# Graph attention with a residual norm: denominators gathered in one bank, turned once, and a new share of the work between the engines

## The chip, the cores and the metric

The kernel runs on the 8 cores of one Trainium2 chip, each core with its own 1024 of the 8192 rows; no data goes between cores. The metric is the device time of the slowest core, in microseconds (us). The comparison is between the kernel before and the changed one.

## The reference, cut to what matters

```python
Wh, We = x @ W, entity_embs @ W                      # (8192, 64) each
scores = (Wh @ a1)[:, None] + (We @ a2)[None, :]     # (8192, 8192), rank one before the next line
e = where(scores > 0, scores, 0.2 * scores)
e = where(adj > 0, e, -9e15)                         # adj: a sparse 0/1 matrix of int32, its diagonal 1
h = elu(softmax(e, axis=1) @ entity_embs + x)
out = layernorm(x + h)                               # over the 64 features
```

A row's output needs a numerator (the exponentials times the 64 entity features, summed over 8192 entities) and a denominator (the exponentials summed). The scores themselves are a sum of one number for the row and one for the entity. The bulk is reading the matrix adj (one eighth of it for each core), making 8192 x 1024 exponentials in each core, and multiplying them by the features.

## The kernel before, in words

Entities lie on the partitions, 127 in a tile (partition 96 is kept for a guard row), 65 tiles in all; the 1024 rows of the core lie along the free axis. A tile k goes through these steps:

- GpSimd's queue loads the tile of adj as bf16 into `mask` (line 383); VectorE turns it into a code (`find_code`, line 776).
- The 65 tiles are cut into 5 segments of 2, 11, 12, 16 and 24 tiles (`SEGMENTS`). For each segment VectorE takes the maximum of its codes (`find_largest`, line 792, `fold_largest`, line 800), TensorE turns it (line 549), VectorE makes from it one shift for each row, the guard (`make_guard`, lines 812 to 820), and TensorE and ScalarE spread it as a row (`spread_beta`, line 557; `keep_beta_row`, line 435). The guard is added to the scores either by two small products of TensorE for each tile (line 583, the first `ROW_TILES[s]` tiles of a segment) or because SyncE's queue has copied the row into partition 96 of the mask (line 360, the other tiles).
- `score(k)`: TensorE makes the scores in one of 3 slots of `z` in PSUM (line 577). For a tile "on ScalarE" (`BY_ACT`, by the share `ON_ACT[s]`), ScalarE has first written a relu there (line 412), and then makes the exponential from the slot (line 419). For the other tiles VectorE makes the exponent from the slot (line 834), and ScalarE makes the exponential in place (line 422). A relu is issued 3 uses of the slots ahead (`RELU_AHEAD`), so it goes to the slot that the exponential just before it on ScalarE has read.
- `weigh(k)`: TensorE multiplies the exponentials by the features into the bank `acc` (line 597). `add_up(k)`: TensorE sums the exponentials of a pair of tiles over the partitions into one line for each of four groups of 32 partitions of the bank `acc_den` (line 613), with a column of ones as the weights. For 7 of the 12 pairs of the last segment GpSimd's queue adds the exponentials up by DMA into 3 sums instead (lines 390 and 394), and `add_up_sums` takes these at the end (line 623).
- At the end of a segment ScalarE copies `acc` and `acc_den` out (`evict_acc`, line 442, `evict_den`, line 449), TensorE turns both by transposes (`turn_den`, line 630, `turn_acc`, line 639), and ScalarE keeps them (`keep_sums`, lines 453 and 455). `join_dens` and the other joins of VectorE bring the segments to one scale (lines 895 to 914), from 11 tiles into the last segment on. After the last tile come the last denominators, the numerator (lines 948 to 962), the elu and the layer norm.

The order on each engine is written out by hand: `USES` lists what goes through the 3 slots of `z` in turn, TensorE takes two tiles' scores and then weighs and adds up with a lag of 2 tiles, and VectorE spreads the codes and maxima of the next segment evenly between the exponents of this one.

## Time and profile before

| what | value |
|---|---|
| time, median of 3 runs | 198.13 us (197.84 to 198.24) |
| the profiled execution, its own time | 198.25 us |
| its span on the slowest core (core 4) | 196.7 us, so 1.55 us lie around it |
| spans of the 8 cores | 194.5 to 196.7 us |
| TensorE busy | 150.3 us (76%) |
| ScalarE busy | 133.2 us (68%) |
| VectorE busy | 133.0 us (68%) |
| GpSimd busy | 31.7 us (16%) |

The shares are means over stages of different kinds. In the page's 40 slices of about 4.9 us TensorE is at 9 tenths or more in nearly all from 44 us to 190 us, and nearly idle before. The DMA engines are at 9 tenths until about 113 us and then fall silent, as adj has arrived by then. A matmul in float32 shows as two records of each kind, and the ends of pipelined matmuls are modelled, so the distance between the pieces of the chain of waits is the better measure of what TensorE needs.

### The profile page before, as it was taken

To read this page: it belongs to the slowest core of one execution; us is meant where nothing else is said; L and a number is where in the kernel's file an instruction comes from. 1 tells how busy PE (TensorE), PEld (TensorE's weight loads), DVE (VectorE), ACT (ScalarE), POOL (GpSimd) and SP (SyncE) were. 2 spreads that over 40 slices of the span, in tenths; PEclk is the share of its full clock that TensorE was granted. 3 is DMA by queue.
4 is the path that set the end of the run, shared out by engine and by line. 5 is a ranking of instruction groups with operands and counts; after the bars stand their busy time and mean duration, and the time that the engine had idled before them with its cause. 6 is when DMAs were issued, how large, how long until landed. Compare 5 with 4: busy or idle time off the path is not lost.

```text
span 196.7 us, 2876 instructions; the slowest of 8 cores (194.5 to 196.7 us)
## 1 busy us (share of the span) xinstructions
PE 150.3 (76%) x789; PEld 41.7 (21%) x789; DVE 133.0 (68%) x257; ACT 133.2 (68%) x142; POOL 31.7 (16%) x49
## 2 busy tenths in 40 slices
PE   1404350259999789999999999899999989999700
PEld 0103100111232222232221322232232212322200
DVE  3287669659992799987893968734234598970493
ACT  3003224066979799886999998899799979893210
POOL 7920000000000000000000000000577834500000
...
GB/s 46 204 176 174 172 165 238 227 181 177 170 175 172 177 163 182 172 172 171 176 182 175 133 7 0 0 0 13 212 161 196 197 197 162 198 177 0 3 2 53
DMA packets 5442, 27.33 MB, mean 139 GB/s; under 512 B 856, under 2 KB 946, under 8 KB 4018
## 3 DMA queue, kind: packets, MB, share of 16 engines
...
q14 instruction: 9, 0.07, 0.2%
q10 hardware_dynamic: 144, 0.00, 0.0%
...
## 4 chain that ended last, share of the span: by engine, by line
PE 52%; DVE 12%; issue 12%; DMA 12%; ACT 9%; POOL 1%; DVEq 1%; ACTq 0%; POOLq 0%
PE acc L597 22%; PE z L577 12%; DMA mask<-adj 12%; PE acc_den L613 10%; ACT z L412 3%; PE z L583 3%; ACT probs L419 2%; DVE largest L792 2%; PE z L549 1%; DVE largest L800 1%; PE z L630 1%; DVE probs L834 1%; ACT probs L422 1%; DVE mask L776 1%; ACT beta_row L435 1%
## 5 line engine op out<-in xcount | busy, mean ns | idle before, releaser
L412 ACT ACTIVATE z<-s_row,t 128x1024 f32<-128x1024 f32 x46 | 51.3, 1114 | 8.9 <-DVE t_max L812 5.8
L597 PE MATMUL acc<-probs,ent_sb 128*64 128x512 f32 x204 | 52.7, 626 | 0.7 <-ACT probs L422 0.7
L419 ACT ACTIVATE probs<-z,t 128x1024 f32<-128x1024 f32 x38 | 41.5, 1106 | 8.3 <-PE z L577 4.3
L577 PE MATMUL z<-mask,score_weights 128*128 128x512 bf16 x130 | 38.6, 396 | 3.3 <-ACT beta_row L435 2.5
L776 DVE TENSOR_SCALAR mask<-mask,w_col 128x1024 bf16<-128x1024 bf16 x65 | 28.5, 481 | 4.8 <-DMA mask<-adj 4.3
L792 DVE TENSOR_TENSOR largest<-largest,mask 128x2048 bf16<-128x2048 bf16 (+1 forms) x24 | 28.7, 1196 | 0.3 <-DVE mask L776 0.2
L834 DVE SCALAR_TENSOR_TENSOR probs<-s_row,t_neg,z 128x1024 f32<-128x1024 f32 x13 | 16.6, 1280 | 16.9 <-PE z L577 15.4
L613 PE MATMUL acc_den<-probs,ones 128*1 128x512 f32 x188 | 25.8, 596 | 0.0
L390 POOL DMA_DIRECT2D mask<-mask x3 | 1.7, 555 | 129.3 <-ACT mask L419 127.6
L422 ACT ACTIVATE probs<-probs,t_col 128x1024 f32<-128x1024 f32 x13 | 14.9, 1143 | 6.1 <-DVE probs L834 6.1
L597 PEld LDWEIGHTS acc<-probs,ent_sb 128*64 128x64 f32 x204 | 12.2, 138 | 25.1 <-issue 24.8
L577 PEld LDWEIGHTS z<-mask,score_weights 128*128 128x128 bf16 x130 | 9.1, 98 | 34.0 <-issue 31.1
L549 PE MATMUL z<-ident_bf,largest 128*128 128x128 bf16 x40 | 3.8, 253 | 13.6 <-DVE largest L800 13.6
L597 PE MATMUL acc<-mask,ent_sb 128*64 128x512 f32 x56 | 13.9, 607 | 0.0
L834 DVE SCALAR_TENSOR_TENSOR mask<-s_row,t_neg,z 128x1024 f32<-128x1024 f32 x6 | 7.7, 1276 | 7.9 <-PE z L583 7.2
L379 POOL TENSOR_TENSOR largest<-largest,ent_sb 128x320 f32<-128x320 f32 x11 | 12.9, 1174 | 0.0
L464 ACT ACTIVATE s_row<-z 128x1024 f32<-128x1024 f32 x1 | 1.0, 1023 | 15.0 <-PE z L533 15.0
L812 DVE TENSOR_REDUCE t_max<-z 128x8 f32<-128x1024 f32 x5 | 6.1, 1225 | 5.1 <-PE z L549 5.1
L383 POOL DMA_DIRECT2D mask<-adj x17 | 9.2, 624 | 0.3 <-issue 0.3
L419 ACT ACTIVATE mask<-z,t 128x1024 f32<-128x1024 f32 x8 | 8.8, 1097 | 0.6 <-PE z L577 0.6
L583 PE MATMUL z<-beta_row,ones_bf 1*128 1x512 bf16 x40 | 8.6, 428 | 0.0
L422 ACT ACTIVATE mask<-mask,t_col 128x1024 f32<-128x1024 f32 x6 | 6.9, 1143 | 1.4 <-DVE mask L834 1.3
...
## 6 DMA issues: line engine op xcount, KB each, us to landing
...
```

What stands on the lines that cost most here:

```text
L379: nc.gpsimd.tensor_tensor(ent_parts, before, ent_sb[:, k:k + CHUNK, :], ALU.add).then_inc(ent_added, 1)
L383: pool.dma_start(mask[:, at:end, :], adj[c, :, i:i + end - at, :]).then_inc(adj_in[q], 16)
L412: nc.scalar.activation(scores(u % Z_SLOTS), s8_row[:], ACT.Relu, bias=t_8[:, k:k + 1]).then_inc(relu_made, 1)
L419: ins = nc.scalar.activation(probs_of(k), scores(slot), ACT.Exp, bias=t_2[:, k:k + 1])
L422: ins = nc.scalar.activation(probs_of(k), probs_of(k), ACT.Exp, bias=t_col[:, k:k + 1])
L577: mm = pe.matmul(z[:, slot, half], score_weights[:], mask[:, k, half_cols(half)], start=not BY_ACT[k], stop=True, skip_group_check=True)
L583: mm = pe.matmul(z[:, slot, half], ones_bf[at:at + 1, :], beta_row[at:at + 1, s % 2, :], start=False, stop=True, skip_group_check=True)
L597: mm = pe.matmul(acc[half * F:(half + 1) * F, :], ent_sb[:, k, :], probs_of(k)[:, half_cols(half)], start=(k == FIRST[s]), stop=(k == FIRS ...
L613: mm = pe.matmul(acc_den[at:at + 1, :], ones[:, 0:1], probs_of(q)[:, half_cols(half)], start=(PAIR[q] == FIRST_ADDED_UP[s]), stop=True, sk ...
L776: nc.vector.tensor_scalar(mask[:, k, :], mask[:, k, :], 0.0, w_col[:, k:k + 1], ALU.is_gt, ALU.mult).then_inc(code_made, 1)
L792: nc.vector.tensor_tensor(to, before, mask[:, first:last + 1], ALU.max).then_inc(largest_made, 1)
L834: nc.vector.scalar_tensor_tensor(out=probs_of(k), in0=s8_row[:], scalar=t_neg8[:, k:k + 1], in1=scores(Z_OF[k]), op0=ALU.max, op1=ALU.add) ...
```

## The change

- Denominators: the weights of `add_up` are no longer a column of ones but 5 columns of `pick`, of which the segment's own is one and the others zero. So each segment's sums go to a line of its own, and all 5 segments stay in the one bank to the end. The first four `evict_den`, `turn_den` and second copies of `keep_sums` go, as does the wait of a segment's first pair on the eviction. At the end one eviction and 4 products of the bank with `den_pick` (128 x 10, ones) take the place of the 4 transposes; VectorE then scales and adds all segments at once, and `join_dens` becomes one small instruction.
- Last sums: the last `acc` is evicted, turned and taken up by VectorE in two halves, in two slots.
- VectorE sums one pair of tiles each in segment 3 (tiles 37 and 38) and in segment 4 (59 and 60), 3 tiles after its exponentials (`sum_probs`); TensorE takes these two sums in `add_up_sums`, which then has 5.
- Guard rows: `ROW_TILES` goes from [2, 5, 4, 3, 6] to [4, 6, 4, 3, 2]; the first segment has only 2 tiles. So 17 tiles instead of 20 have the products of line 583.
- Shares: the tiles whose exponent VectorE makes were 1 (segment 0), 16, 19, 22 (segment 2), 28, 32, 36, 40 (segment 3) and 11 in segment 4 (43 to 63, every other one). They are 28, 32, 36, 40 and 12 in segment 4 (42 to 64, every other one).
- Places: the sums of a segment are turned one tile sooner (`SUMS_AT`), the joins begin 18 instead of 11 tiles into the last segment (tile 59 instead of 52), the entity sum comes one tile later, and the buffers of the exponentials are taken by longest unused. `CUTS` gives the same pieces as before, since 5 was a cut already.

Three kinds of lines are left out of the diff: names and semaphores, the bookkeeping of the sums, and GpSimd's loop, which issues the same as before.

```diff
@@ -22,13 +22,13 @@
 FAR = 2.0 ** 40
 NO_ENTITY = 1.0e30
 SEGMENTS = [2, 11, 12, 16, 24]
-ON_ACT = [0.36, 0.97, 0.7, 0.75, 0.52]
+ON_ACT = [0.54, 1, 0.95, 0.75, 0.49]
 LEADS = [1, 4, 6, 5]
-ROW_TILES = [2, 5, 4, 3, 6]
+ROW_TILES = [4, 6, 4, 3, 2]
 T_TILES = [0, 25]
-T_AT = [0, 17]
+T_AT = [0, 18]
 T_BLOCK = 16
-CUTS = [18, 25]
+CUTS = [5, 18, 25]
 ENT_AFTER_PIECE = [0, 2]
 BANK = 512
 Z_SLOTS = 3
@@ -37,13 +37,15 @@
 GUARD_STEPS = 4
 BETA_AT = 2
 EVICT_AT = 1
-SUMS_AT = 4
-JOIN_AT = 11
-ENT_SUM_AT = 59
+SUMS_AT = 3
+JOIN_AT = 18
+ENT_SUM_AT = 60
 LAG = 2
-ADDED_PAIRS = [0, 1, 2, 3, 4, 7, 8]
-ACCUMULATORS = 3
-LATE_PAIRS = 4
+ADDED_PAIRS = [[], [], [], [], [0, 1, 2, 3, 4, 7, 8]]
+ACCUMULATORS = [0, 0, 0, 0, 3]
+LATE_PAIRS = [0, 0, 0, 0, 4]
+SUMMED_PAIRS = [[], [], [], [6], [9]]
+SUM_LAG = 3
...
-    PAIR, SLOT, BEFORE, pairs = [], [], [], 0
+    PAIR, SLOT, BEFORE, pairs, last_in = [], [], [], 0, {}
     for s in range(S):
-        ring = RING // 2 + (LATE_PAIRS if s + 1 == S else 0)
-        for i in range(-(-SEGMENTS[s] // 2)):
-            at = (pairs + i) % (RING // 2) if s + 1 < S else (pairs + i) % ring
-            BEFORE.append(max([q for q in range(pairs + i) if SLOT_PAIR[q] == at], default=None) if pairs + i else None)
-            SLOT_PAIR = [at] if pairs + i == 0 else SLOT_PAIR + [at]
-        for i in range(SEGMENTS[s]):
-            PAIR.append(pairs + i // 2)
-            SLOT.append(SLOT_PAIR[PAIR[-1]] * 2 + i % 2)
-        pairs += -(-SEGMENTS[s] // 2)
+        for i in range(0, SEGMENTS[s], 2):
+            at = min(range(RING // 2 + LATE_PAIRS[s]), key=lambda q: last_in.get(q, -1))
+            BEFORE.append(last_in.get(at))
+            last_in[at] = pairs
+            for j in range(min(2, SEGMENTS[s] - i)):
+                PAIR.append(pairs)
+                SLOT.append(at * 2 + j)
+            pairs += 1
...
+    ADDED = [k for k in range(KT) if PAIR[k] - PAIR[FIRST[SEG[k]]] in ADDED_PAIRS[SEG[k]]]
...
+    SUMMED = [k for k in range(KT) if PAIR[k] - PAIR[FIRST[SEG[k]]] in SUMMED_PAIRS[SEG[k]]]
...
+        pick = sb_t("pick", [P, S, S])
+        den_pick = sb_t("den_pick", [P, HALVES, S])
...
-            return slice(part * CB, (part + 1) * CB)
+        def in_part(rows, part):
+
+            by_half = rows.rearrange("p (h c) f -> p h c f", h=HALVES)
+            return by_half[:, :, part * CB // 2:(part + 1) * CB // 2]
+
+        def blocks_of(part):
+            return [h * CB + c for h in range(HALVES) for c in range(part * CB // 2, (part + 1) * CB // 2)]
...
-                nc.scalar.activation(acc_sb[:], acc[:], ACT.Copy).then_inc(acc_evicted, 1)
-
-            def evict_den(s):
-
-                act.wait_ge(probs_used, PAIR[FIRST[s + 1] - 1] + 1)
-                if s > 0:
-                    act.wait_ge(sums_turned, s)
+                parts = 1 if s + 1 < S else 2
+                for part in range(parts):
+                    columns = slice(part * BANK // parts, (part + 1) * BANK // parts)
+                    nc.scalar.activation(acc_sb[:, columns], acc[:, columns], ACT.Copy).then_inc(acc_evicted, 1)
+
+            def evict_den():
+
+                act.wait_ge(probs_used, PAIR[KT - 1] + 1)
                 nc.scalar.activation(den_sb[:], acc_den[:], ACT.Copy).then_inc(den_evicted, 1)
 
             def keep_sums(s, slot):
                 act.wait_ge(sums_turned, s + 1)
                 nc.scalar.activation(num_seg[:, s].rearrange("p (h c) f -> p c h f", h=HALVES),
-                                     z[:, slot, 0].rearrange("p (c h f) -> p c h f", c=CB, h=HALVES), ACT.Copy)
-                nc.scalar.activation(den_parts[:, s].rearrange("p (c q) -> p c q", c=CB),
-                                     z[:, slot, 1].rearrange("p (c q w) -> p c q w", c=CB, q=4)[:, :, :, 0], ACT.Copy
+                                     z[:, slot, 0].rearrange("p (c h f) -> p c h f", c=CB, h=HALVES), ACT.Copy
                                      ).then_inc(sums_kept, 1)
...
-                if k in ADDED and ENDS_PAIR[k]:
+                if k in ADDED + SUMMED and ENDS_PAIR[k]:
                     mm.then_inc(probs_used, 1)
                 if k + 1 in FIRST:
                     mm.then_inc(weighed, 1)
@@ -605,39 +638,46 @@
 
                 s = SEG[k]
                 pair = [k] if SLOT[k] % 2 == 0 else [k - 1, k]
-                if pair[0] == FIRST[s] and s > 0:
-                    pe.wait_ge(den_evicted, s)
                 for q in pair:
                     for half in range(HALVES):
                         at = (SLOT[q] % 2 * HALVES + half) * P // 4
-                        mm = pe.matmul(acc_den[at:at + 1, :], ones[:, 0:1], probs_of(q)[:, half_cols(half)],
-                                       start=(PAIR[q] == FIRST_ADDED_UP[s]), stop=True, skip_group_check=True)
+                        mm = pe.matmul(acc_den[at:at + S, :], pick[:, s, :], probs_of(q)[:, half_cols(half)],
+                                       start=(PAIR[q] == 0), stop=True, skip_group_check=True)
                 mm.then_inc(probs_used, 1)
 
             def add_up_sums():
 
-                for q in range(ACCUMULATORS):
-                    pe.wait_ge(den_added[q], 16 * len(ADDED[q::ACCUMULATORS]))
+                for q, s in enumerate(SUM_SEG):
+                    if q < ADDING_SUMS:
+                        pe.wait_ge(den_added[q], 16 * TURNS[q])
+                    else:
+                        pe.wait_ge(summed, SUMS_MADE[max(k for k in SUMMED if SEG[k] == s)])
                     for half in range(HALVES):
                         at = (q % 2 * HALVES + half) * P // 4
-                        pe.matmul(acc_den[at:at + 1, :], ones[:, 0:1], p_sums[q][:, half_cols(half)],
+                        pe.matmul(acc_den[at:at + S, :], pick[:, s, :], p_sums[q][:, half_cols(half)],
                                   start=False, stop=True, skip_group_check=True)
 
-            def turn_den(s, slot):
-
-                pe.wait_ge(den_evicted, s + 1)
+            def turn_den(slot):
+
+                pe.wait_ge(den_evicted, 1)
                 for c in range(CB):
-                    mm = pe.matmul(z[:, slot, 1, c * P:(c + 1) * P], den_sb[:, c * P:(c + 1) * P], ident[:],
-                                   start=(c == 0), stop=(c == CB - 1), is_transpose=True)
-                if s + 1 == S:
-                    mm.then_inc(last_den_turned, 1)
+                    mm = pe.matmul(z[:, slot, 1, c * HALVES * S:(c + 1) * HALVES * S], den_sb[:, c * P:(c + 1) * P],
+                                   den_pick[:].rearrange("p h s -> p (h s)"), start=(c == 0), stop=(c == CB - 1))
+                mm.then_inc(last_den_turned, 1)
 
             def turn_acc(s, slot):
 
                 pe.wait_ge(acc_evicted, s + 1)
                 for c in range(CB):
+                    first_of_two = s + 1 == S and c == CB // 2
+                    if first_of_two:
+                        mm.then_inc(sums_turned, 1)
+                        pe.wait_ge(acc_evicted, s + 2)
+                        pe.wait_ge(probs_made, KT)
+                        slot = (slot + 1) % Z_SLOTS
                     mm = pe.matmul(z[:, slot, 0, c * P:(c + 1) * P], acc_sb[:, c * P:(c + 1) * P], ident[:],
-                                   start=(c == 0), stop=(c == CB - 1), is_transpose=True)
+                                   start=(c == 0 or first_of_two), stop=(c == CB - 1 or (s + 1 == S and c + 1 == CB // 2)),
+                                   is_transpose=True)
                 mm.then_inc(sums_turned, 1)
 
...
-                        if q + 1 < S:
-                            turn_den(q, slot)
...
+            nc.vector.memset(pick[:], 0.0)
...
+            nc.vector.memset(pick[:].rearrange("p a b -> p (a b)")[:, 0:S * S:S + 1], 1.0)
             nc.vector.tensor_copy(ident_bf[:], ident[:])
+            by_group = ident[:].rearrange("p (t h w) -> p t h w", t=2, h=HALVES)[:, :, :, 0:S]
+            nc.vector.tensor_tensor(den_pick[:], by_group[:, 0], by_group[:, 1], ALU.add)
...
+            def sum_probs(k):
+
+                if k == FIRST_SUMMED[SEG[k]]:
+                    return
+                dve.wait_ge(probs_made, k + 1)
+                to, before = p_sums[SUM_OF[k]], p_sums[SUM_OF[k]]
+                if PAIR[k] == PAIR[FIRST_SUMMED[SEG[k]]]:
+                    before = probs_of(k - 1)
+                elif SUMS_MADE[k] > 1:
+                    dve.wait_ge(summed, SUMS_MADE[k] - 1)
+                nc.vector.tensor_tensor(to, before, probs_of(k), ALU.add).then_inc(summed, 1)
...
-            def join_dens():
-
+            def count_no_edge():
+
+                nc.vector.tensor_scalar(den_seg[:, S], no_edge[:], float(M), None, ALU.mult)
                 dve.wait_ge(scale_made, 1)
                 dve.wait_ge(sums_kept, S - 1)
-                parts = den_parts[:].rearrange("p s (c q) -> p s c q", c=CB)
-                to = den_seg[:, 0:S - 1].rearrange("p s (h c) -> p s c h", h=HALVES)
-
-                then(nc.vector.tensor_tensor(to, parts[:, :, :, 0:HALVES], parts[:, :, :, HALVES:4], ALU.add))
-                then(nc.vector.tensor_tensor(den_seg[:, 0:S - 1], den_seg[:, 0:S - 1], scale[:, 0:S - 1], ALU.mult))
-                then(nc.vector.tensor_reduce(den[:], den_seg[:, 0:S - 1].rearrange("p s b -> p b s"), AX_X, ALU.add))
-
-                then(nc.vector.scalar_tensor_tensor(out=den[:], in0=no_edge[:], scalar=float(M), in1=den[:],
-                                                    op0=ALU.mult, op1=ALU.add))
...
+                if k - SUM_LAG in SUMMED:
+                    sum_probs(k - SUM_LAG)
...
-            then(nc.vector.tensor_reduce(den_seg[:, S - 1].rearrange("p (h c) -> p h c", h=HALVES),
-                                         z[:, last, 1].rearrange("p (c t h w) -> p h c t w", c=CB, t=2, h=HALVES)[:, :, :, :, 0],
-                                         AX_X, ALU.add))
-            then(nc.vector.tensor_tensor(den_seg[:, S - 1], den_seg[:, S - 1], scale[:, S - 1], ALU.mult))
-            then(nc.vector.tensor_tensor(den[:], den[:], den_seg[:, S - 1], ALU.add))
+            den_turned = z[:, last, 1, 0:CB * HALVES * S].rearrange("p (c h s) -> p c h s", c=CB, h=HALVES)
+            then(nc.vector.tensor_tensor(den_seg[:, 0:S].rearrange("p s (h c) -> p c h s", h=HALVES), den_turned,
+                                         scale[:].rearrange("p s (h c) -> p c h s", h=HALVES), ALU.mult))
+            then(nc.vector.tensor_reduce(den[:], den_seg[:].rearrange("p s b -> p b s"), AX_X, ALU.add))
             then(nc.vector.reciprocal(inv_den[:], den[:]))
             nc.vector.tensor_tensor(scale[:, S - 1], scale[:, S - 1], inv_den[:], ALU.mult).then_inc(tail_step, 1)
             tail_steps += 1
             dve.wait_ge(num_made, 2)
             then(nc.vector.tensor_tensor(num, num, stretch(inv_den[:]), ALU.mult))
             then(nc.vector.tensor_tensor(num, num, x_sb[:], ALU.add))
-            dve.wait_ge(sums_turned, S)
-            for b in range(RB):
-                at = b % CB * P + b // CB * F
-                ins = nc.vector.scalar_tensor_tensor(out=h[:, b, :], in0=z[:, last, 0, at:at + F], scalar=scale[:, S - 1, b:b + 1],
-                                                     in1=num[:, b, :], op0=ALU.mult, op1=ALU.add)
-                if b % CB == CB - 1:
-                    ins.then_inc(h_made, 1)
+            for part in range(2):
+                dve.wait_ge(sums_turned, S + part)
+                for b in blocks_of(part):
+                    at = b % CB * P + b // CB * F
+                    ins = nc.vector.scalar_tensor_tensor(out=h[:, b, :], in0=z[:, (last + part) % Z_SLOTS, 0, at:at + F],
+                                                         scalar=scale[:, S - 1, b:b + 1], in1=num[:, b, :],
+                                                         op0=ALU.mult, op1=ALU.add)
+                ins.then_inc(h_made, 1)
```

## Rows read from the trace of the kernel before

**Rows 1.** Busy time by stretch, the slowest core: length, each engine's busy us (instructions), clock, DMA.

```profile
43.65:73.65 30.00, 28.13 (x147) 7.33 (x147) 24.02 (x46) 25.09 (x26) 0.00 (x0) 1.00 1.01 174
73.65:102.20 28.55, 27.55 (x158) 6.91 (x156) 25.13 (x39) 24.70 (x27) 0.00 (x0) 1.00 1.03 175
102.20:136.40 34.20, 33.50 (x193) 8.79 (x191) 22.64 (x38) 31.94 (x35) 0.00 (x0) 1.00 0.31 53
136.40:179.15 42.75, 41.72 (x197) 10.83 (x198) 24.72 (x31) 38.68 (x40) 21.83 (x26) 1.00 0.81 172
```

**Rows 2.** The chain of waits, pieces of TensorE: start, us, engine, output, line.

```profile
56.29 0.59 PE z L630 x4
...
58.76 0.97 PE acc_den L613 x8
...
77.79 0.32 PE z L583 x2
...
179.76 1.27 PE acc_den L623 x10
181.05 0.41 PE acc_den L623 x2
```

**Rows 3.** Groups by line and shape: busy us, mean ns, idle before and its cause.

```profile
L449 ACT ACTIVATE den_sb<-acc_den 128x512 f32<-128x512 f32 x5 | 3.0, 597 | 3.4 <-PE acc_den L613 3.4
...
L720 DVE TENSOR_TENSOR largest<-ent_sb,wa 128x1024 f32<-128x1024 f32 x3 | 3.7, 1222 | 3.3 <-DMA ent_sb<-ent 3.2
...
L455 ACT ACTIVATE den_parts<-z 128x16 f32<-128x16 f32 x4 | 0.7, 175 | 0.0
```

**Rows 4.** Timeline, VectorE ahead of the second segment: start, us, line, operation.

```profile
28.99 1.22 DVE L792 TENSOR_TENSOR largest<-largest,mask 128x2048 bf16<-128x2048 bf16 x1
30.13 1.27 DVE L834 SCALAR_TENSOR_TENSOR probs<-s_row,t_neg,z 128x1024 f32<-128x1024 f32 x1
31.32 0.87 DVE L776 TENSOR_SCALAR mask<-mask,w_col 128x1024 bf16<-128x1024 bf16 x2
```

**Rows 5.** Timeline of segment 2: a wait of TensorE, and ScalarE late in it.

```profile
88.78 0.61 PE L549 MATMUL z<-ident_bf,largest 128*128 128x128 bf16 x8 [0.71 <-DVE largest L800]
...
97.72 1.10 ACT L412 ACTIVATE z<-s_row,t 128x1024 f32<-128x1024 f32 x1
98.85 1.11 ACT L419 ACTIVATE probs<-z,t 128x1024 f32<-128x1024 f32 x1
...
100.06 1.12 ACT L412 ACTIVATE z<-s_row,t 128x1024 f32<-128x1024 f32 x1
```

**Rows 6.** Timeline, the copying of the last segment's guard row, and the score after it.

```profile
131.83 1.47 SPq L360 DMA_DIRECT2D mask<-beta_row  x2
...
139.23 0.60 PE L577 MATMUL z<-mask,score_weights 128*128 128x512 bf16 x2
```

**Rows 7.** Timeline, a small addition of VectorE beside GpSimd, and GpSimd's last addition.

```profile
155.96 1.50 DVE L896 TENSOR_TENSOR den_seg<-den_seg,scale 128x32 f32<-128x32 f32 x1
156.24 1.16 POOL L379 TENSOR_TENSOR largest<-largest,ent_sb 128x320 f32<-128x320 f32 x1
...
167.14 1.17 POOL L379 TENSOR_TENSOR largest<-largest,ent_sb 128x320 f32<-128x320 f32 x1
```

**Rows 8.** Timeline of the end: the last exponential, and the denominators to the numerator.

```profile
178.04 1.11 ACT L419 ACTIVATE probs<-z,t 128x1024 f32<-128x1024 f32 x1 [0.18 <-issue]
...
183.26 0.42 PEld L630 LDWEIGHTS z<-ident,den_sb 128*128 128x128 f32 x4 [0.81 <-issue]
183.26 0.66 PE L630 MATMUL z<-ident,den_sb 128*128 128x128 f32 x4
...
184.02 0.17 DVE L948 TENSOR_REDUCE den_seg<-z 128x8 f32<-128x16 f32 x1 [8.02 <-PE z L630]
...
185.83 0.63 PE L639 MATMUL z<-ident,acc_sb 128*128 128x128 f32 x4 [0.90 <-ACT acc_sb L442]
...
186.92 1.63 DVE L962 SCALAR_TENSOR_TENSOR probs<-z,scale,mask 128x64 f32<-128x64 f32 x8 [0.17 <-DVE mask L958]
```

92 lines of the change are left out of this document (58 added, 34 removed).

## The prediction

> **What bounds the kernel now.** I read the granted clock of all cores first (0.978 to 0.982, no die behind), then the page's slices, then busy time by stretch, and last the chain of waits and the timelines. The stretches of [rows 1] run from one exponential of ScalarE to another: tiles 2 to 12, 13 to 24, 25 to 40, 41 to 64, so they are segments 1 to 4. What the reader is to see is how near two engines are in them. TensorE is busy 28.13 of 30.00, 27.55 of 28.55, 33.50 of 34.20 and 41.72 of 42.75 us. ScalarE is busy 25.09, 24.70, 31.94 and 38.68 us. VectorE has room everywhere, with 22.6 to 25.1 us in stretches of 28.5 to 42.8. DMA is full to about 113 us (share 1.03, then 0.31), but TensorE is already behind the data then, so its end is not what the kernel waits for. In short: TensorE sets the pace from 44 us on, and ScalarE is some 3 to 4 us behind it in segments 2 to 4. Ahead of that lies a start in which VectorE, after the second piece of adj, works without a gap towards segment 1's guard [rows 4]. Behind it lies a tail from the last exponential, at 178.04 + 1.11 = 179.15 us, through denominators and VectorE [rows 8]. All clocks in [rows 1] are 1.00, the 2.4 GHz level, so no term here needs a clock.
>
> **The change, part by part.** Terms are against the profiled execution's 198.25 us (span 196.7 and 1.55 around it), which is 0.12 above the median of 198.13.
>
> *Start.* Tile 1's exponent leaves VectorE for ScalarE, which is idle there. The next code starts 31.32 - 30.13 = 1.19 us later because of it [rows 4]. All of segment 1's guard hangs on that queue. If adj's next piece is late, less is won: 0 to -1.2. The row has no wait for DMA in front of the code, so I take -1.1. The new small writes of VectorE (`pick`, `den_pick`) lie where it waits for the entities; nothing.
>
> *Segment 1 (30.00 us).* TensorE loses one `turn_den`, 0.59 us, and gains one guard row, 0.32 us [rows 2]; ScalarE loses a copy of 0.60 and one of 0.18 us [rows 3]. Both ends: 0 to -0.9 (TensorE's net and its share of idle). I take TensorE's net, -0.3.
>
> *Segment 2 (28.55 us).* Here three exponents go from VectorE to ScalarE, which must now make a relu for each. TensorE: 27.55 - 0.59 = 26.96. ScalarE by busy time: 24.70 - 0.60 - 0.18 + 3 x 1.11 = 27.25. But a relu goes to the slot that the exponential before it has just read, so ScalarE waits for its own result: relu to relu is 100.06 - 97.72 = 2.34 us where the two instructions last 2.21 [rows 5]. Twelve such tiles need 28.1 us, and three copies of 0.60 (numerator out, numerator kept, guard row) make 29.9. So the segment lies between 27.25 (-1.3) and 29.9 (+1.35). A wait of 0.71 us of TensorE for VectorE's maximum [rows 5] goes, as VectorE has 3 x 1.27 us less [rows 4] to do. What is late next is ScalarE. I take 28.85, nearer to the longer end because all 12 tiles now have that form: +0.3.
>
> *Segment 3 (34.20 us).* TensorE loses a turn and the sum of pair 6, 0.59 + 0.97 [rows 2]; ScalarE 0.78 [rows 3]. If TensorE stays the bound, -1.56; if ScalarE is, -0.78. Their room differs by 1.56 us [rows 1]. I take -1.1. VectorE's own addition of two tiles costs about 1.22 us (same shape and type, [rows 3]) and falls at tile 41, where it idles.
>
> *Segment 4 (42.75 us).* TensorE loses a turn, four guard rows and the sum of pair 9: 0.59 + 4 x 0.32 + 0.97 = 2.84 [rows 2]. ScalarE loses two copies and one relu, 0.78 + 1.11 = 1.89. I take -2.3, between them. The guard row by DMA is now needed at the third tile instead of the seventh. It was issued at 131.83 and the third tile's score came at 139.23 [rows 6], 7.4 us later; nothing. SyncE's queue has nothing behind it but the output.
>
> *Sums at the end.* Three sums took 1.27 + 0.41 = 1.68 us, two of them side by side in 0.84 [rows 2]. Five need a third round: +0.84. VectorE's two sums are ready earlier, so the two new waits cost nothing; if one were late, everything to the end would be. The fifth may run beside a part of the last pair, so the low end is +0.4.
>
> *Tail.* Before, 4 loads of 128 columns took 0.42 us, 0.105 each, and the turn 0.66 [rows 8]. A float32 product that is no transpose shows two loads (8 records for 4 products, [rows 2]), so 8 loads, 0.84 us, with only 10 columns to hide them: +0.25, at most +0.8, at least 0. VectorE then has three small steps instead of four up to the reciprocal; one is 0.17 us long itself [rows 8], with its semaphore some 0.25: -0.25. The halved numerator: turned at 185.83 + 0.63 = 186.46, but VectorE took it up only at 186.92, after its own work on the denominators [rows 8]. Splitting what is not waited for gives nothing, and two copies of half size cost a little more than one, which is hidden too. Tail: 0, from -0.4 to +0.7.
>
> *Joins.* Moved to tile 59 and after, four scalings, three additions and the entities' part stand between and behind VectorE's last exponents. Behind exponent 64 come three additions of 512 elements (1024 take 1.22, [rows 3]; say 0.7 each) and eight small steps like the 1.63 us of line 962 [rows 8]: 3.7 us, against 8.02 us that VectorE waited before the denominators [rows 8]. Nothing, with some 4 us of cover. A two-input addition of VectorE of only 32 elements took 1.50 us beside GpSimd's [rows 7], where a small step takes about 0.2; GpSimd's last one ended at 168.31, about when tile 59 is taken up. The Trainium skill, GPSIMD Engine Reference, Specifications, says that GpSimd's way to SBUF is shared with VectorE and that VectorE's instructions with two SBUF inputs contend for it. By that rule the joins and the two sums would each be longer if GpSimd still worked; by the rows it has stopped.
>
> Sum: -1.1 - 0.3 + 0.3 - 1.1 - 2.3 + 0.84 + 0 = -3.7, so 198.25 - 3.7 = 194.6 us.
>
> **The rivals.**
>
> *TensorE stays the bound throughout.* For it: it is busy 96 to 98% of segments 2 to 4, and ScalarE has 3 to 4 us of room. Against it: 2.34 us for each ScalarE tile. Then -1.2 - 0.3 - 1.3 (turn and the wait of 0.71) - 1.56 - 2.84 + 0.84 = -6.4: 191.9 us.
>
> *ScalarE is the bound in segments 1 to 4.* For it: segments 1 and 2 are now wholly its tiles at 2.34 us, and one late tile holds a slot of three. Then -1.1 + 0 + 1.35 - 0.78 - 1.89 + 0.84 + 0.3 = -1.3: 197.0 us.
>
> *VectorE's queue at the end becomes the bound, and the kernel slower.* Place: from tile 59 on. If its eight additions and scalings there are lengthened as in [rows 7], by 1.3 us each, that is 10.4 us, against about 4 us of cover: +6.4 on the forecast, 201.0 us. It decides from the point where the cover is gone, some three of the eight lengthened ones, and the kernel is slower than before from six. Against it is only where GpSimd's work ends; if GpSimd lags by 5 us it comes true.
>
> **How the numbers follow.** Forecast 0.50, TensorE-bound 0.20, ScalarE-bound 0.20, VectorE late 0.10. A measurement of this kernel can tell about 0.2% (0.4 us) from no change. The forecast and the first rival are faster wholly; of the second some 0.03 lies within 0.2% and 0.01 beyond; of the third about 0.07 is slower and 0.02 the same. So faster 0.87, same 0.05, slower 0.08. The range reaches from the first rival to a little beyond the second, 192.0 to 197.2, and leaves out the third and some of the first.
>
> **What would show it.** Segment 1's guard chain starts 1.1 us sooner; ScalarE's relu to relu stands near 2.3 us all through segments 1 and 2, with idle gaps of TensorE there; segment 2's stretch of the same tiles is no shorter than 28 us; segment 4's stretch is near 40.5; line 623's group has 20 records in about 2.5 us; the new turn has 8 loads in about 0.85 us. VectorE's numerator waits for its own steps, not for TensorE. It would be wrong if TensorE shows no gaps in segment 2, if VectorE waits less than 1 us ahead of the last denominators, or if the first two tiles by DMA in segment 4 wait for the guard row.

## The result, and the profile after

The kernel with the change took 194.82 us (median, 194.41 to 194.96) where the kernel before took 198.19 us (197.84 to 198.42). The ratio is 0.983, with a 95% interval of 0.981 to 0.985. The profiled execution took 194.96 us, its span is 193.3 us, and the cores lie between 190.9 and 193.3 us.

The first fence answers [rows 1]. It is the busy time by stretch of the slowest core, with the same columns, between the exponentials of the same tiles.

```profile
42.66:72.83 30.17, 28.30 (x145) 7.11 (x145) 24.54 (x47) 24.55 (x24) 0.00 (x0) 1.00 1.02 175
72.83:101.43 28.60, 27.32 (x154) 6.54 (x152) 21.85 (x36) 27.44 (x28) 0.00 (x0) 1.00 1.03 174
101.43:134.16 32.73, 31.73 (x180) 8.34 (x178) 22.03 (x32) 30.44 (x31) 0.00 (x0) 1.00 0.34 58
134.16:175.93 41.77, 40.29 (x191) 10.83 (x194) 24.28 (x28) 38.02 (x38) 21.86 (x26) 1.00 0.83 177
```

The profiled executions differ by 198.25 - 194.96 = 3.29 us. By these stretches the start gave -0.99 (43.65 to 42.66), segment 1 +0.17, segment 2 +0.05, segment 3 -1.47 and segment 4 -0.98. All that comes after the last exponential gave 19.10 to 19.03, -0.07. ScalarE now stands beside TensorE in segment 2 (27.44 and 27.32 us of 28.60), where before it had 2.85 us less than TensorE [rows 1].

Segments 3 and 4 have to be read together, because the work at the border between them has changed places. Before, ScalarE made the relu of tile 42 between the exponentials of tiles 39 and 40 (the first three lines, core 4 before). Tile 42 is VectorE's now, so the two exponentials follow each other (the last two lines, core 7 after), and the stretch of segment 3 ends some 1.03 us sooner for that alone.

```profile
132.99 1.11 ACT L419 ACTIVATE probs<-z,t 128x1024 f32<-128x1024 f32 x1
134.20 1.12 ACT L412 ACTIVATE z<-s_row,t 128x1024 f32<-128x1024 f32 x1
135.25 1.13 ACT L422 ACTIVATE probs<-probs,t_col 128x1024 f32<-128x1024 f32 x1
```

```profile
132.00 1.11 ACT L455 ACTIVATE probs<-z,t 128x1024 f32<-128x1024 f32 x1
133.02 1.14 ACT L458 ACTIVATE probs<-probs,t_col 128x1024 f32<-128x1024 f32 x1
```

The next fence is the waits of TensorE, 132 to 176 us: who waited for whom, us in all, times, the longest. Segment 4 took less time than before, yet it has small waits for both of the other engines.

```profile
PE z L610 <- ACT z L448: 0.5, 1, 0.5
PE z L610 <- ACT mask L455: 0.4, 1, 0.4
PE z L610 <- DVE mask L876: 0.3, 1, 0.3
```

The timeline of the same core shows where they come from: start, us, engine, line, operation, and the idle time ahead with what ended it. Its first lines belong to segment 1, then two to segment 2, then the begin of segment 4, then the end.

```profile
36.00 1.01 PE L582 MATMUL z<-ident_bf,largest 128*128 128x128 bf16 x8 [8.58 <-DVE largest L842]
...
41.00 1.01 PE L610 MATMUL z<-mask,score_weights 128*128 128x512 bf16 x2 [0.94 <-ACT beta_row L471]
...
47.60 1.70 PE L644 MATMUL acc_den<-probs,pick 128*5 128x512 f32 x8
...
49.24 0.60 PE L610 MATMUL z<-mask,score_weights 128*128 128x512 bf16 x2
...
88.37 1.12 ACT L448 ACTIVATE z<-s_row,t 128x1024 f32<-128x1024 f32 x1
...
90.61 1.12 ACT L448 ACTIVATE z<-s_row,t 128x1024 f32<-128x1024 f32 x1
...
134.63 1.28 DVE L876 SCALAR_TENSOR_TENSOR mask<-s_row,t_neg,z 128x1024 f32<-128x1024 f32 x1 [1.10 <-PE z L616]
...
136.78 0.53 POOL L417 DMA_DIRECT2D mask<-mask  x1 [125.60 <-ACT mask L455]
136.90 1.37 DVE L935 TENSOR_TENSOR scale<-beta_all,beta_kept 128x40 f32<-128x40 f32 x1
...
137.33 0.88 POOL L407 TENSOR_TENSOR largest<-ent_sb 128x320 f32<-128x320 f32 x1
...
138.51 1.13 DVE L938 TENSOR_SCALAR no_edge<-t_all 128x8 f32<-128x8 f32 x1
...
140.09 1.28 DVE L876 SCALAR_TENSOR_TENSOR mask<-s_row,t_neg,z 128x1024 f32<-128x1024 f32 x1
...
141.52 0.59 PE L610 MATMUL z<-mask,score_weights 128*128 128x512 bf16 x2 [0.32 <-DVE mask L876]
...
144.45 0.59 PE L610 MATMUL z<-mask,score_weights 128*128 128x512 bf16 x2 [0.48 <-ACT z L448]
...
145.48 0.59 PE L610 MATMUL z<-mask,score_weights 128*128 128x512 bf16 x2 [0.44 <-ACT mask L455]
...
175.05 2.31 PE L657 MATMUL acc_den<-mask,pick 128*5 128x512 f32 x18
...
179.59 0.97 PEld L664 LDWEIGHTS z<-den_pick,den_sb 128*128 128x128 f32 x8 [0.81 <-issue]
179.59 1.06 PE L664 MATMUL z<-den_pick,den_sb 128*128 128x10 f32 x8
...
180.76 0.23 DVE L1000 TENSOR_TENSOR den_seg<-z,scale 128x40 f32<-128x40 f32 x1 [2.12 <-PE z L664]
...
182.35 0.79 PE L678 MATMUL z<-ident,acc_sb 128*128 128x128 f32 x4 [0.69 <-ACT acc_sb L481]
...
183.51 1.63 DVE L1013 SCALAR_TENSOR_TENSOR probs<-z,scale,mask 128x64 f32<-128x64 f32 x8 [0.17 <-DVE mask L1008]
```

The reader is to see line 935. It is an addition of 40 elements a partition, issued 0.12 us after GpSimd began to issue its first DMA, and it took 1.37 us. Line 938, 8 elements, took 1.13 us. Both belong to `join_guards` (L931 to L940 of the kernel after, seven instructions), which makes the exponents of `scale` from all guards. Both end when an addition of GpSimd has ended: line 935 at 138.27, some 0.07 us after the addition of 137.33, and line 938 at 139.64, 0.04 us after the next one. The small steps stand in VectorE's queue behind the exponent of tile 42 (134.63) and ahead of that of tile 44 (140.09). TensorE's waits of 0.32, 0.48 and 0.44 us, 1.24 in all, follow within 6 us. In the kernel before the same two lines (881 and 884 there) lay ahead of GpSimd's first issue, since VectorE's first tile of the segment was 43. Its timeline:

```profile
134.21 0.20 DVE L881 TENSOR_TENSOR scale<-beta_all,beta_kept 128x40 f32<-128x40 f32 x1
...
134.65 0.17 DVE L884 TENSOR_SCALAR no_edge<-t_all 128x8 f32<-128x8 f32 x1
...
137.97 0.53 POOL L390 DMA_DIRECT2D mask<-mask  x1 [126.79 <-ACT mask L419]
```

### The profile page after: what moved, and what is told of

It reads as the page before. It is cut to its first block, busy times and chain, and to the rows that moved or that the text cites. A ratio compares the mean times of both kernels' runs of the same rounds, so it can differ in the third digit from the quotient of the medians.

```text
span 193.3 us, 2808 instructions; the slowest of 8 cores (190.9 to 193.3 us)
## 1 busy us (share of the span) xinstructions
PE 147.1 (76%) x763; PEld 41.1 (21%) x763; DVE 130.3 (67%) x255; ACT 134.5 (70%) x138; POOL 31.7 (16%) x49
## 2 busy tenths in 40 slices
DMA packets 5449, 27.32 MB, mean 141 GB/s; under 512 B 858, under 2 KB 954, under 8 KB 4026
## 4 chain that ended last, share of the span: by engine, by line
PE 45%; issue 14%; ACT 14%; DVE 12%; DMA 12%; POOL 1%; DVEq 1%; ACTq 0%; POOLq 0%
PE acc L630 20%; PE z L610 12%; DMA mask<-adj 12%; ACT probs L455 9%; PE acc_den L644 7%; ACT z L448 3%; DVE largest L834 2%; PE z L616 2%; DVE mask L876 1%; PE z L582 1%; PE acc_den L657 1%; DVE largest L842 1%; ACT beta_row L471 1%; DVE mask L818 1%; DVE probs L1013 1%
## 5 line engine op out<-in xcount | busy, mean ns | idle before, releaser
L448 ACT ACTIVATE z<-s_row,t 128x1024 f32<-128x1024 f32 x49 | 54.6, 1115 | 13.8 <-DVE t_max L854 10.3
L455 ACT ACTIVATE probs<-z,t 128x1024 f32<-128x1024 f32 x41 | 44.7, 1103 | 7.3 <-PE z L616 4.9
L630 PE MATMUL acc<-probs,ent_sb 128*64 128x512 f32 x196 | 49.8, 625 | 0.0
L644 PE MATMUL acc_den<-probs,pick 128*5 128x512 f32 x172 | 23.4, 609 | 0.0
L417 POOL DMA_DIRECT2D mask<-mask x3 | 1.7, 583 | 125.6 <-ACT mask L455 125.6
L876 DVE SCALAR_TENSOR_TENSOR probs<-s_row,t_neg,z 128x1024 f32<-128x1024 f32 x8 | 10.2, 1281 | 16.8 <-PE z L610 16.8
L630 PEld LDWEIGHTS acc<-probs,ent_sb 128*64 128x64 f32 x196 | 12.1, 139 | 23.4 <-issue 23.4
L876 DVE SCALAR_TENSOR_TENSOR mask<-s_row,t_neg,z 128x1024 f32<-128x1024 f32 x8 | 10.2, 1279 | 8.5 <-PE z L610 7.4
L630 PE MATMUL acc<-mask,ent_sb 128*64 128x512 f32 x64 | 15.7, 606 | 0.0
L407 POOL TENSOR_TENSOR largest<-largest,ent_sb 128x320 f32<-128x320 f32 x11 | 13.2, 1200 | 0.0
L582 PE MATMUL z<-ident_bf,largest 128*128 128x128 bf16 x40 | 3.9, 253 | 12.1 <-DVE largest L842 12.1
L458 ACT ACTIVATE mask<-mask,t_col 128x1024 f32<-128x1024 f32 x8 | 9.1, 1141 | 3.0 <-DVE mask L876 3.0
L458 ACT ACTIVATE probs<-probs,t_col 128x1024 f32<-128x1024 f32 x8 | 9.1, 1139 | 0.0
L421 POOL DMA_DIRECT2D mask<-mask x7 | 6.8, 971 | 6.6 <-DMA mask<-probs 2.5
## 6 DMA issues: line engine op xcount, KB each, us to landing
mask<-adj POOLq DMA_DIRECT2D x3, 768.0 KB, 26.8
```

Of the source, the lines that this page charges most:

```text
L407: nc.gpsimd.tensor_tensor(ent_parts, before, ent_sb[:, k:k + CHUNK, :], ALU.add).then_inc(ent_added, 1)
L421: pool.dma_start(to, probs_of(k), accum_op=ALU.add).then_inc(den_added[SUM_OF[k]], 16)
L448: nc.scalar.activation(scores(u % Z_SLOTS), s8_row[:], ACT.Relu, bias=t_8[:, k:k + 1]).then_inc(relu_made, 1)
L455: ins = nc.scalar.activation(probs_of(k), scores(slot), ACT.Exp, bias=t_2[:, k:k + 1])
L458: ins = nc.scalar.activation(probs_of(k), probs_of(k), ACT.Exp, bias=t_col[:, k:k + 1])
L630: mm = pe.matmul(acc[half * F:(half + 1) * F, :], ent_sb[:, k, :], probs_of(k)[:, half_cols(half)], start=(k == FIRST[s]), stop=(k == FIRS ...
```

## The experiments

Each kernel is the one after the change with the edit shown. The table gives stages in us, each the mean over all 8 cores of the profiled execution. L1 to L4 are the starts of TensorE's turns of the maximum for segments 1 to 4 (line 549 before, 582 after), each some tiles ahead of its segment. "den" is the end of the last product into `acc_den`, "num" VectorE's first step on the last numerator. e1 to e4, e5 to e8 and e9 to e12 each ran beside their own runs of the kernel before (199.06, 199.01 and 198.3 us), so whole times are compared by the ratio to it. What follows "num" is left out: on the mean of the cores it is 9.65 to 9.8 us in all kernels but e2 (9.9), e7 and e11 (10.0).

| kernel | to L1 | L1-L2 | L2-L3 | L3-L4 | L4-den | den-num | ratio, 95% interval |
|---|---|---|---|---|---|---|---|
| before | 36.35 | 27.61 | 23.85 | 37.62 | 55.87 | 4.60 | |
| after | 35.59 | 27.42 | 23.21 | 38.09 | 53.24 | 4.86 | 0.983, 0.981 to 0.985 |
| e1_same | 36.26 | 27.19 | 23.29 | 38.09 | 53.09 | 4.86 | 0.982, 0.980 to 0.985 |
| e2_bank_only | 36.95 | 27.37 | 23.93 | 37.20 | 54.99 | 4.85 | 0.994, 0.992 to 0.996 |
| e3_tile1_on_vector | 36.86 | 27.40 | 23.22 | 38.09 | 52.00 | 4.85 | 0.980, 0.978 to 0.983 |
| e4_segment2_on_vector | 36.51 | 27.28 | 27.87 | 37.41 | 52.08 | 4.86 | 1.002, 0.999 to 1.005 |
| e5_guards_joined_sooner | 36.28 | 27.41 | 23.36 | 38.03 | 52.01 | 4.85 | 0.977, 0.975 to 0.980 |
| e6_rows_old | 36.41 | 26.58 | 23.60 | 37.99 | 53.08 | 4.85 | 0.982, 0.980 to 0.984 |
| e7_no_vector_sums | 36.51 | 27.42 | 23.29 | 38.08 | 53.93 | 4.86 | 0.989, 0.986 to 0.993 |
| e8_joins_at_11 | 36.23 | 27.40 | 23.23 | 38.12 | 52.91 | 4.86 | 0.983, 0.980 to 0.986 |
| e9_sooner_rows_old | 35.57 | 27.09 | 23.36 | 37.96 | 52.63 | 4.86 | 0.978, 0.975 to 0.981 |
| e10_sooner_row5 | 35.70 | 27.37 | 23.37 | 37.98 | 52.00 | 4.86 | 0.977, 0.975 to 0.979 |
| e11_sooner_row5_more_sums | 35.48 | 27.32 | 23.27 | 38.03 | 51.53 | 4.86 | 0.973, 0.971 to 0.975 |
| e12_sooner_whole_acc | 35.70 | 27.59 | 23.23 | 38.16 | 52.09 | 4.87 | 0.978, 0.975 to 0.980 |

### The change again, and the bank alone

e1 has no edit. It gives the ratio again and shows which stages can be read: L2-L3 to L4-den repeat within 0.15 us, the time to L1 only within 0.67. The 0.15 of L4-den is one core. Seven cores of e1 have 53.2 us, as all eight have in the run of the change, and core 1 has 52.02. On core 1 line 935 was not lengthened:

```profile
137.20 0.53 POOL L417 DMA_DIRECT2D mask<-mask  x1 [126.02 <-ACT mask L455]
137.30 0.20 DVE L935 TENSOR_TENSOR scale<-beta_all,beta_kept 128x40 f32<-128x40 f32 x1
```

So a mean of L4-den mixes two kinds of cores wherever some have line 935 short and some long (e1, e6 and e8), and there like cores have to be compared.

> The changed kernel as it is, as the reference for the other kernels beside it. Expected 194.8 us, ratio 0.983 to the kernel before.

e2 keeps only the bank, its turn by products, the halves and the new order of the buffers:

```diff
-ON_ACT = [0.54, 1, 0.95, 0.75, 0.49]
-ROW_TILES = [4, 6, 4, 3, 2]
-CUTS = [5, 18, 25]
-SUMS_AT, JOIN_AT, ENT_SUM_AT = 3, 18, 60
-SUMMED_PAIRS = [[], [], [], [6], [9]]
+ON_ACT = [0.36, 0.97, 0.7, 0.75, 0.52]
+ROW_TILES = [2, 5, 4, 3, 6]
+CUTS = [18, 25]
+SUMS_AT, JOIN_AT, ENT_SUM_AT = 4, 11, 59
+SUMMED_PAIRS = [[], [], [], [], []]
```

(`T_AT` is [0, 17] again as well.)

> One bank for the denominators, one turn by a product and the last sums in two parts; all shares, guard rows, places and sums as in the kernel before. Theory (TensorE sets the pace in segments 3 and 4, and is near it in 1 and 2): four turns of 0.59 us go from TensorE and 4 x 0.78 us of copies from ScalarE, the last turn costs about 0.45 us more: -2.36 + 0.3 = -2.0, so 196.1 us. Rival (the two engines wait for each other so often that a short piece taken from TensorE is not won, as the traces up to 130 us suggest): -0.6 of segment 4 and +0.3 at the end, so 197.9 us.

Measured 0.994, or 1.15 us. Three turns of 0.59 us went ahead of L4 (1.77 us of TensorE), but L1-L4 is only 89.08 - 88.50 = 0.58 shorter. Segment 4 gave 0.88 and the tail took 0.25 back. The result lies between the two expectations: TensorE's work paid for a part only, as it waits for the other engines in between.

### Shares of ScalarE

```diff
 e3_tile1_on_vector
-ON_ACT = [0.54, 1, 0.95, 0.75, 0.49]
+ON_ACT = [0.36, 1, 0.95, 0.75, 0.49]
 e4_segment2_on_vector
-ON_ACT = [0.54, 1, 0.95, 0.75, 0.49]
+ON_ACT = [0.54, 1, 0.7, 0.75, 0.49]
```

> The changed kernel with tile 1's exponent again made by VectorE, nothing else. Theory: segment 1's guard and all behind it come 1.0 us later, so 195.8 us, with the turn of segment 1's maximum at 37.0 us instead of 36.0. Rival (the clock of TensorE rises at its own moment near 47 to 49 us, so part of an earlier start is given back before it): +0.5 to +0.6, 195.3 us.

L1 came 0.60 us later than in e1, part of the -1.1 expected. The time did not follow, because L4-den fell by 1.09, and by 1.2 against the cores of e1 with line 935 long. The timeline of e3 (slowest core) shows why:

```profile
136.92 0.20 DVE L935 TENSOR_TENSOR scale<-beta_all,beta_kept 128x40 f32<-128x40 f32 x1
136.97 0.54 POOL L417 DMA_DIRECT2D mask<-mask  x1 [125.75 <-ACT mask L455]
...
137.36 1.07 DVE L938 TENSOR_SCALAR no_edge<-t_all 128x8 f32<-128x8 f32 x1
```

Here line 935 began 0.05 us ahead of GpSimd's issue, and it lasted 0.20 us. Beginning 0.12 us behind it, it lasted 1.37. Line 938 is long here too, and L4-den is 52.0 on all cores all the same, so it is the length of line 935 that costs. That pointed to e5.

> The changed kernel with tiles 16, 19 and 22 again made by VectorE (share 0.7 in segment 2), nothing else. Theory (ScalarE bounds segment 2 in the changed kernel, its relus wait for its own exponentials): TensorE's waits there go, about 1 us, and the wait of 0.7 us for VectorE's maximum comes back: -0.4, so 194.4 us. Rival (VectorE's queue: its exponents delay the maximum and the guard of segment 3, and two engines' waits add up): +0.7, so 195.5 us.

Both expectations missed: giving three tiles of segment 2 back to VectorE costs the whole gain of the change. The timeline of e4, slowest core:

```profile
79.07 0.49 DVE L818 TENSOR_SCALAR mask<-mask,w_col 128x1024 bf16<-128x1024 bf16 x1 [2.91 <-DMA mask<-adj]
...
80.61 1.27 DVE L876 SCALAR_TENSOR_TENSOR probs<-s_row,t_neg,z 128x1024 f32<-128x1024 f32 x1
...
81.97 1.15 ACT L458 ACTIVATE probs<-probs,t_col 128x1024 f32<-128x1024 f32 x1 [2.23 <-DVE probs L876]
...
84.28 0.59 PE L610 MATMUL z<-mask,score_weights 128*128 128x512 bf16 x2 [2.30 <-ACT z L448]
84.80 3.15 PE L630 MATMUL acc<-probs,ent_sb 128*64 128x512 f32 x8
```

The exponent of tile 16 stands in VectorE's queue behind a code of a later segment, and that code waited 2.91 us for adj. The wait runs on through ScalarE (2.23) to TensorE (2.30). Then a second cost starts. The stretches of e4, same core, columns as above:

```profile
79.00:84.28 5.28, 2.98 (x21) 0.83 (x18) 5.21 (x8) 3.04 (x4) 0.00 (x0) 1.00 1.02 174
84.28:89.28 5.00, 5.00 (x18) 0.79 (x19) 1.85 (x3) 3.49 (x4) 0.00 (x0) 0.66 1.06 174
```

After 5.28 us with 2.98 us of work, the granted clock is 0.66 for 5 us, so part of the stretch is at the level of 1.2 GHz. Eight products that take 1.94 us elsewhere took 3.15. The cores split on it: 0, 3, 4 and 5, with the lower clock, have L2-L3 of 29.1 to 29.4 us, and 1, 2, 6 and 7, with a clock of 1.00, have 26.3 to 26.5. The change has 23.2. So the waits cost about 3.2 us, and the clock 2.9 more on four cores. The kernel before had the old share without this; why was only argued (its VectorE came to the code later), not tried. As the cost comes from DMA and the clock, e4 can't tell whether ScalarE bounds segment 2.

### Joining the guards sooner

```diff
-                if k == FIRST[S - 1] + 1:
+                if k == FIRST[S - 1] - 2:
                     join_guards()
```

> The changed kernel with the joining of the guards (lines 931 to 940, nine small instructions of VectorE) taken up at tile 39 instead of 42, so before GpSimd's first work and not behind the exponent of tile 42. Theory: in the changed kernel two of these instructions take 1.38 and 1.13 us beside GpSimd instead of 0.20 and 0.17, the exponent of tile 44 stands behind them, and TensorE waits 0.32 + 0.47 + 0.44 us; with that gone the stretch from the last guard's turn to the end of the denominators is 52.0 us instead of 53.2: 1.2 us faster, ratio 0.976. Rival (these waits of TensorE only stand where the waits for ScalarE would): no change, ratio 0.982.

The timeline of e5, core 4:

```profile
128.60 0.20 DVE L935 TENSOR_TENSOR scale<-beta_all,beta_kept 128x40 f32<-128x40 f32 x1
...
129.05 0.17 DVE L938 TENSOR_SCALAR no_edge<-t_all 128x8 f32<-128x8 f32 x1
...
136.06 0.54 POOL L417 DMA_DIRECT2D mask<-mask  x1 [124.87 <-ACT mask L455]
...
137.69 1.28 DVE L876 SCALAR_TENSOR_TENSOR mask<-s_row,t_neg,z 128x1024 f32<-128x1024 f32 x1 [2.51 <-PE z L610]
```

The seven steps now lie 7 us ahead of GpSimd's first issue and are short again, and VectorE waits 2.51 us for TensorE before its exponent. L4-den went from 53.09 to 52.01, and from 53.24 to 52.01 on cores with line 935 long. That difference of 1.23 us is what was expected, and TensorE's three waits were 1.24. The ratio is 0.977 against 0.982, 1.0 us. What the place of `join_guards` costs the change is shown: 1.2 us, on each core on which line 935 is lengthened. (The expectation speaks of nine instructions; there are seven.)

### Guard rows, sums and joins

```diff
 e6_rows_old
-ROW_TILES = [4, 6, 4, 3, 2]
+ROW_TILES = [2, 5, 4, 3, 6]
 e7_no_vector_sums
-SUMMED_PAIRS = [[], [], [], [6], [9]]
+SUMMED_PAIRS = [[], [], [], [], []]
 e8_joins_at_11
-JOIN_AT = 18
+JOIN_AT = 11
```

> The changed kernel with the old guard rows (ROW_TILES 2, 5, 4, 3, 6), nothing else: one tile fewer by TensorE's small products in segment 1, four more in segment 4. Theory (TensorE bounds segment 4): +4 x 0.32 - 0.3 = +1.0 us, ratio 0.987. Rival (the first tiles of segment 4 have room in TensorE, as VectorE's late exponent holds them up): +0.2, ratio 0.983.

Four guard rows given back to TensorE, 1.28 us of its work in segment 4, cost nothing on the mean (53.08 and 53.09 us). The reading was that TensorE spends in them what it otherwise waits behind `join_guards`; e9 tests this. The cores of e6 bear it out already. Six have line 935 long and 53.2 us, as without the rows. Two have it short and 52.63, where core 1 of e1 has 52.02.

> The changed kernel without VectorE's two sums: TensorE adds up the pairs of tiles 37, 38 and 59, 60 again and has 3 sums at the end instead of 5. Theory: +2 x 0.97 - 0.84 = +1.1 us, ratio 0.988. Rival (what TensorE saves in the middle is lost to waits for ScalarE, only the third round of sums at the end is on the path): -0.4 us, ratio 0.980.

The ratio rose by 0.007, 1.4 us, so VectorE's two sums pay. From L1 to den it took 1.06 us more than e1, where TensorE's work is 2 x 0.97 - 0.84 = 1.10 more, but that agreement is luck. Of the 1.06, 0.23 lies in L1-L2, which the edit doesn't touch and in which the cores spread by a us in any run. L4-den rose by 0.84, by 0.7 against cores with line 935 long and by 1.9 against those with it short, and e7 is like neither: the seven steps come later against GpSimd's work there, so line 935 is short and line 932, which has two inputs as well, is long. Timeline of e7, core 4:

```profile
137.07 1.20 DVE L932 SCALAR_TENSOR_TENSOR beta_kept<-beta_kept,beta 128x40 f32<-128x40 f32 x1
```

How much the sums are worth is therefore not shown. Nor do they shorten the stretch of segment 3: without them it is 32.73 us on core 4 of e7, as in the change, and with the old share in e2 it is 33.76.

> The changed kernel with the joins of the segments from 11 tiles into the last segment on, as before, instead of 18: they then stand beside GpSimd's additions. Theory (one step of VectorE between two exponents, each lengthened to at most 1.9 us, with 1.8 us idle in a pair of tiles): at most +0.3 us, ratio 0.983. Rival (VectorE's queue decides there, as in the forecast's third rival): each lengthened step delays the exponent behind it by some 1.3 us, +1.5 us or more, ratio 0.990.

L4-den is 53.4 us on the five cores with line 935 long and 52.1 on the three with it short, each 0.12 more than the like cores of e1 have. So the joins beside GpSimd cost 0.12 us, and the whole time does not tell them from the joins at tile 59. The third rival's mechanism, steps of the joins that are lengthened beside GpSimd, is hidden there.

### With the guards joined sooner

e9 is e5 with e6's edit, e10 is e5 with the second number of `ROW_TILES` at 5 and nothing else, e11 is e10 with one more pair for VectorE, e12 is e5 with the last numerator whole.

```diff
 e9_sooner_rows_old
+ROW_TILES = [2, 5, 4, 3, 6]
 e10_sooner_row5
+ROW_TILES = [4, 5, 4, 3, 2]
 e11_sooner_row5_more_sums
+ROW_TILES = [4, 5, 4, 3, 2]
+SUMMED_PAIRS = [[], [], [], [6], [6, 9]]
 e12_sooner_whole_acc
-                parts = 1 if s + 1 < S else 2
+                parts = 1
-                    first_of_two = s + 1 == S and c == CB // 2
+                    first_of_two = False
```

(e12's products then stop at the last block, and VectorE waits for and reads one slot.)

> Guards joined at tile 39 and the old guard rows (2, 5, 4, 3, 6). Theory (the four guard rows taken off TensorE in segment 4 were worth nothing only because VectorE's held-up exponent gave TensorE the time): now they count, the stretch from the last guard's turn to the end of the denominators is 52.0 + 4 x 0.32 = 53.3 us, and less a third of a us in segment 1: ratio 0.982. Rival (TensorE has room there in any case, as it waits for ScalarE): the stretch stays at 52.0 to 52.4, ratio 0.977.

Now the same four rows cost 0.62 us behind L4 (52.63 against 52.01), about half of their 1.28, as they should if the idle time behind `join_guards` had hidden them in e6. The whole time doesn't show it (0.978 and 0.977), for L1-L4 is 0.39 us shorter than in e5, as it was 0.40 shorter in e6 than in e1. Whether the second number of `ROW_TILES` does that, e10 tests.

> Guards joined at tile 39, and segment 1 with 5 guard rows by TensorE instead of 6. Theory (TensorE bounds segment 1, as the run with the old rows came 0.4 us sooner to the last guard): -0.3 to -0.4 us against the guards joined sooner alone, ratio 0.975. Rival (segments 1 and 2 wait for ScalarE): no change, 0.977.

By the means, a row more or less in segment 1 is worth nothing (L1-L2 27.37 and 27.41), and L1-L4 is 88.72, not the 88.41 of e9. But these means mix cores of different kinds. TensorE's products take longer at first (two for the scores 1.01 us, and 0.60 later), and on each core the last long product for scores or numerators starts 8.9, 9.8 or 10.6 us after L1 (last section). L1-L2 by these three kinds, over all runs of the changed kernel and its variants but e2:

| last long product after L1 | 6 rows in segment 1 | 5 rows |
|---|---|---|
| 8.9 us | 26.70 (6 cores) | 26.42 (6 cores) |
| 9.8 us | 27.01 (23 cores) | 26.66 (8 cores) |
| 10.6 us | 27.76 (35 cores) | 27.51 (18 cores) |

On like cores one row less gives 0.25 to 0.35 us, as its 0.32 us of TensorE would have it. So the theory holds and the rival's "no change" doesn't. What hid it is that seven of e10's eight cores are of the slowest kind, against five of e5's. Six of e6's are of the fastest, which is where its short L1-L4 comes from.

> As the kernel with guards joined sooner and 5 guard rows in segment 1, and VectorE also adds the pair of tiles 53 and 54 to its sum, which costs TensorE no further round at the end. Theory (TensorE bounds segment 4, VectorE has 1.9 us free in a pair of tiles): -0.97 us, the stretch at the end 51.0 us, ratio 0.970. Rival (VectorE's additions of two inputs stand beside GpSimd there, are lengthened to 2.5 us, and hold up the exponent behind them): +0.3 us or more.

The fastest of all: 193.03 us, ratio 0.973, which is faster than the kernel before and than the change (0.982 and 0.983). Timeline of e11, slowest core, VectorE's addition and the sums at the end:

```profile
158.79 1.22 DVE L890 TENSOR_TENSOR mask<-probs 128x1024 f32<-128x1024 f32 x1
...
173.82 2.01 PE L657 MATMUL acc_den<-mask,pick 128*5 128x512 f32 x16 [0.42 <-DMA mask<-mask]
```

L4-den fell by 0.47 on the mean (the cores lie between 51.34 and 51.75) where the pair's sum is 0.97 us. Most of the rest shows as a new wait: TensorE reaches the sums at the end 0.42 us before GpSimd's last addition by DMA has landed.

> Guards joined at tile 39, and the last numerator evicted and turned in one part instead of two. Theory (VectorE takes the numerator up only when its own work on the denominators is done, 0.3 us after the second half is turned): no change, ratio 0.977, the tail from the last product to the first step on the numerator the same within 0.1 us. Rival (the halves are what hides the turn): +0.3 us.

The numerator in one piece changes nothing: den-num is 4.87 against 4.86.

## Why the prediction was right, and where its steps missed

The mechanism holds: TensorE's removed work pays in segments 3 and 4, a little is won at the start, and segments 1 and 2 stay as they were. Forecast -3.7, profiled -3.29. That the sum came so near is in part luck: some 1.2 us were lost at `join_guards`, which the prediction didn't see, and some 0.9 us of waits went that it didn't count. Step by step, by the stretches:

- **Start.** Predicted -1.1, measured -0.99 on the slowest core; on the mean of the cores -0.76, and undoing it alone cost 0.60. Tile 1's exponent is part of it, the rest isn't told from the spread of 0.67.
- **Segment 1.** Predicted -0.3, measured +0.17, outside its bounds of 0 to -0.9. L1-L2, the mean of all cores, fell by 0.19; on the slowest core the moment decides at which its products become fast (last section). The row's 0.32 us is right by the table under e10.
- **Segment 2.** Predicted +0.3, measured +0.05. The reading by which ScalarE's relu to relu sets the pace holds: it is 90.61 - 88.37 = 2.24 us for 2.21 us of work, less than the 2.34 of [rows 5]. TensorE's only waits there are three for ScalarE's relus, 0.33 + 0.64 + 0.31 us on the slowest core, so the gaps that were to show it are there. That ScalarE sets the pace is read from these rows; no run shows it alone. The term was sized a little too high. What the step missed is what VectorE's old share would cost in this schedule, 4.6 us in that stage on the mean, from the wait for DMA and the clock behind it; that DMA's end "is not what the kernel waits for" held for the kernel before and not for e4.
- **Segment 3.** Predicted -1.1, measured -1.47. It looks like TensorE's whole 1.56 and is not. The turn alone gave 0.42 (33.76 us in e2 for 34.18), the sum of pair 6 gives nothing here (32.73 in e7 too), and some 1.03 is the relu of tile 42, which the prediction had counted in segment 4.
- **Segment 4 and the sums.** Predicted -2.3 + 0.84 = -1.46, measured -0.98 in the stretch, and all behind the last exponential, where the sums lie, -0.07. With segment 3, which shares its border, it is -2.56 predicted and -2.52 measured. The sign given for this segment, a stretch near 40.5 us, did not come (41.77), and e5, with the guards joined sooner, has it (40.53). Line 657 has its 20 records, the first 18 in 2.31 us. The near agreement hides the largest miss of the prediction: the place of `join_guards` cost 1.2 us (e5), and waits that are gone gave most of it back (next item). The prediction had found the cause in [rows 7], a small addition of VectorE lengthened to 1.50 us beside GpSimd, and looked for it only at the joins from tile 59. It asked where the moved steps fall, not which steps fall elsewhere because tiles moved: with tile 42 VectorE's instead of 43, seven steps that nobody edited stand beside GpSimd's first work. The Trainium skill, GPSIMD Engine Reference, Specifications, says that GpSimd and VectorE share their way to SBUF, with contention for VectorE's instructions that have two SBUF inputs or run in a mode that uses two ports. Line 935 has two inputs and agrees, 1.37 us against 0.20. Line 938 has one and was lengthened too, 1.13 against 0.17; whether it runs in such a mode no run here shows. Which of GpSimd's instructions does it, the records tell in part: both lines end with one of its additions, and line 935 ran at 0.20 us beside the DMA issue alone (e1, core 1).
- **Why the two nearly cancel.** In e5 L4-den is 3.86 us shorter than before. TensorE's net there is a turn, four rows, two sums less the third round: 0.59 + 1.28 + 1.94 - 0.84 = 2.97. The other 0.9 are waits of the kernel before that are gone. One is 0.67 us of TensorE at 160.96 for ScalarE's exponential; the exponent behind it stood after line 896's 1.50 us [rows 7]. In the kernel before, then, a lengthened step of the joins did cost something. That is argued from rows; with the joins moved back in the changed kernel (e8), of which line 896's step is no longer one, the cost is 0.12 us.
- **Guard rows.** Predicted as 1.28 us of TensorE in segment 4. They were worth nothing where line 935 is long (e6), and 0.6 where it is short (two cores of e6, all of e9). The row by DMA for the third tile never waited, as predicted.
- **Tail.** Predicted 0, measured +0.26 from den to num on the mean. The new turn took 1.06 us where 0.66 stood before [rows 8], +0.40 instead of +0.25, since its 8 loads last 0.97 us and nothing hides them; VectorE's shorter chain gave 0.15 instead of 0.25. Both halves were turned by 183.14, VectorE needed them at 183.51: nothing, as predicted (e12). VectorE waited 2.12 us ahead of the denominators, so it was not late.
- **The rivals.** TensorE as the bound throughout (191.9) is out: it waits in all segments, and e2 returned 1.15 us for 2.36 removed. ScalarE as the bound (197.0) is out by e7, e9, e11 and the table under e10: work of TensorE alone was changed in its favour or against it, and the time followed, if in part. VectorE late from tile 59 is out, as VectorE waited 2.12 us ahead of the denominators, and even beside GpSimd the joins cost 0.12 us (e8). Its mechanism was at work all the same, 17 tiles sooner.
